# Dealing the side pieces of a block unevenly over its places

### What does this kernel compute?

```python
x = x + attention(layernorm(x), ctx, ctx, Wq, bq, Wk, bk, Wv, bv, Wo, bo)
h = layernorm(x)
q = (h @ Wq).reshape(b, t, 2, H, RET // 2)
sim = einsum('btphn,hkpn->pbthk', q, keys)
sc, ix = top_k(sim, 8)                      # for both halves of the key
scores, pk = top_k(all_sums_of(sc[0], sc[1]), 8)
idx = take_along_axis(ix[0] * 64 + ix[1], pk)
w = silu(einsum('btd,bthkd->bthk', h, down_embed[idx])) * softmax(scores)
experts = einsum('bthk,bthkd->btd', w, up_embed[idx])
mlp = silu(h @ Wg + bg) * (h @ Wu + bu) @ Wd + bd
x = x + mlp + experts
```

### Which lines change?

The credit of a place was one number for the kind of block; it becomes a list, indexed by the place within the block (`at` holds the places of the block dealt so far). In an MLP block the six credits sum to 6.0 as before, in an expert block the four to 3.2 as before. No instruction is added or removed; the pieces keep their order and stand at other places.

```diff
-CREDIT = {MLP: 1.0, EXPERT: 0.8}
+
+CREDIT = {MLP: [0.8, 0.3, 0.8, 1.7, 0.7, 1.7], EXPERT: [0.8, 0.8, 0.0, 1.6]}
 RATE, FIRST_RATE = 1.3, 1.7
...
-                state["spent"] -= (RATE if 0 in ready else FIRST_RATE) * CREDIT[ORDER[n][0]]
+                state["spent"] -= (RATE if 0 in ready else FIRST_RATE) * CREDIT[ORDER[n][0]][len(at)]
                 while state["spent"] < 0.0:
                     state["spent"] += next(beside, 1.0)
```

### Where does the old version spend its time?

The page is one execution under the profiler, slowest core; times in us unless marked ns, Lnnn a source line. Parts: engine busy times, 40 slices in busy tenths (PEclk is TensorE's granted clock), DMA queues, the critical chain, the costliest instruction groups (busy, mean ns, idle before and its releaser), DMA issues.

```text
span 2438.1 us, 30342 instructions
## 1 busy us (share of the span) xinstructions
PE 2305.0 (95%) x10216; PEld 1854.6 (76%) x10216; DVE 1739.9 (71%) x3819; ACT 1080.1 (44%) x1600; POOL 1218.0 (50%) x1105
## 2 busy tenths in 40 slices
PE   6679899999999999999999999999999999999999
PEld 4557778777877778777787778878788777877877
DVE  6697757976599665987469676796658966597334
ACT  2334434454344544454344454444544444354333
POOL 2047841777147731676317763177613774157620
PEclk9889999999999999999999999999999999999999
DMA  3534336653476434885258762697437963278933
GB/s 126 214 100 78 71 100 194 122 82 75 125 193 122 79 77 142 184 147 80 59 175 163 106 83 70 202 131 100 79 108 193 130 77 73 83 126 128 94 117 104
DMA packets 160360, 287.08 MB, mean 118 GB/s; under 512 B 49230, under 2 KB 49230, under 8 KB 156750
## 3 DMA queue, kind: packets, MB, share of 16 engines
q1 hardware_dynamic: 127438, 284.56, 54.5%
q0 software_dynamic: 32768, 0.59, 1.0%
HBM read 239.71 MB, written 45.00 MB: 117 GB/s over the span
## 4 chain that ended last, share of the span: by engine, by line
PE 50%; DVE 25%; POOL 11%; issue 9%; ACT 3%; DMA 1%; ACTq 0%; SPq 0%; DVEq 0%; POOLq 0%
PE bank L365 16%; PE bank L367 16%; PE bank L366 16%; POOL routing L1250 11%; PE bank L362 2%; DVE first0L L970 2%; DVE den L822 2%; DVE first1L L970 1%; DVE mx L811 1%; DVE seen L931 1%; DVE gate L989 1%; DVE share L927 1%; DVE same L917 1%; DVE second1L L976 1%; DVE index L868 1%
## 5 line engine op out<-in xcount | busy, mean ns | idle before, releaser
L1250 POOL DMA_INDIRECT routing<-share,place x1024 | 1118.4, 1092 | 749.4 <-issue 368.9
L365 PE MATMUL bank<-zT,first0H 128*128 128x512 f32 x768 | 308.8, 402 | 28.1 <-DVE first0L L970 16.3
L365 PE MATMUL bank<-zT,first1H 128*128 128x512 f32 x768 | 309.7, 403 | 16.0 <-DVE gate L984 10.8
L366 PE MATMUL bank<-zT,first1H 128*128 128x512 f32 x768 | 304.3, 396 | 0.0
L367 PE MATMUL bank<-zT,first1L 128*128 128x512 f32 x768 | 304.2, 396 | 0.0
L367 PE MATMUL bank<-zT,first0L 128*128 128x512 f32 x768 | 303.8, 396 | 0.0
L366 PE MATMUL bank<-zT,first0H 128*128 128x512 f32 x768 | 303.6, 395 | 0.0
L1174 ACT ACTIVATE hid0H<-gate 128x512 fp32r<-128x512 f32 x128 | 80.8, 631 | 407.3 <-PE bank L367 229.7
L1174 ACT ACTIVATE hid1H<-gate 128x512 fp32r<-128x512 f32 x128 | 80.9, 632 | 361.0 <-PE bank L367 181.8
L1242 POOL TENSOR_TENSOR xt<-xt,bd_row 128x512 f32<-128x512 f32 x32 | 49.4, 1546 | 362.3 <-DVE zn L756 351.1
L365 PE MATMUL bank<-second0H,hid0H 128*128 128x512 f32 x512 | 203.3, 397 | 0.0
(11 more groups left out here) (160 smaller groups left out, 4848.6 us busy)
## 6 DMA issues: line engine op xcount, KB each, us to landing
stage<-in_mlp SPq DMA_DIRECT2D x128, 512.0 KB, 8.2
stage<-in_experts SPq DMA_DIRECT2D x256, 256.0 KB, 3.3
routing<-zero SPq DMA_DIRECT2D x64, 512.0 KB, 4.6
stage<-in_mlp SPq DMA_DIRECT2D x128, 256.0 KB, 7.7
dense<-routing SPq DMA_DIRECT2D x128, 256.0 KB, 3.8
routing<-share,place POOLq DMA_INDIRECT x1024
xt<-in_x SPq DMA_DIRECT2D x32, 256.0 KB, 6.5
plane<-in_wqT SPq DMA_DIRECT2D x8, 1024.0 KB, 7.8
```

Source lines behind the costliest of these rows:

```text
L365: pe.matmul(o, lH, rH, start=start, stop=False)
L366: pe.matmul(o, lH, rL, start=False, stop=False)
L1250: g_.indirect_dma_start(out=table[i], out_offset=bass.IndirectOffsetOnAxis(ap=place[i % 2][:, t, k:k + 1], axis=0), in_=share[i % 2][:, t, ...
```

### How long did it take before?

| what | value |
|---|---|
| median of 3 timed runs | 2444.42 us (2441.91 to 2444.87) |
| the profiled execution's own time | 2439.4 us |
| its span | 2438.1 us |
| PE busy | 2305.0 us, 95% of the span |
| DVE busy | 1739.9 us, 71% |
| POOL busy | 1218.0 us, 50% |
| ACT busy | 1080.1 us, 44% |
| the chain that ended last | PE 50%, DVE 25%, POOL 11%, issue 9% |

### Faster or slower?

Change in run time: +0.53%.

The changed kernel takes 2457.3 us (median of 20 runs, 2443.27 to 2471.45) against 2444.76 us (20 runs, 2439.26 to 2452.62) for the kernel before: ratio 1.0053, 95% interval 1.0040 to 1.0065. It is slower by 0.5%. The profiled execution's own time was 2452.07 us, its span 2450.8 us, 12.7 us above the span before.

The account below looks back on a forecast made before the run. The prediction took TensorE to bound the kernel, with only its waits able to change: about 13 us gained at the products, about 5 us lost in side chains, 8 us less, 2436 us, 8 times in 10 between 2417 and 2457.

Parts of the forecast that it names:

- the side chains: Scores and softmax pieces beside the blocks: fuller places 3 and 5 lengthen 27 waits by 0.2 us each, about 5 us.
- TensorE's waits of some 80 us: TensorE after the start: it waits only some 80 us in all, and only those waits can change.
- The gain that was forecast at the products: MLP blocks: `hide` 0.52 us sooner 16 times, first weights' split 0.26 us sooner 19 times, about 13 us at most.
- The other side: Fuller places: dependent attention pieces land together, some 35 stall TensorE 0.5 us each, 2453 us; slower by over 0.2%: 0.28.

### Why was the prediction wrong?

**The main cause.** The changed kernel is 12.5 us slower (2457.3 against 2444.8 us) because the portion of 2.2 us at place 3 of an MLP block takes in two dependent pieces at once, the first and the second turn of the attention's probabilities (each four transposes on TensorE, a copy on ScalarE and a subtraction on VectorE), in four of eight tiles. With these four pairs alone taken apart by one place and no other piece moved, the changed kernel took 2436.1 us, 21 us less and 0.33% below the kernel before; with the pair alone put together in the kernel before, it took 2466.5 us against 2446.5. A second measurement of the changed kernel, on another chip, is 2452.0 us against 2443.2, so that the gain from taking the pairs apart is 18 to 21 us by the ratios; with uneven credits in the MLP blocks alone it is 13 us. Each pair costs TensorE one unbroken wait of about 2.6 us where it had 0.6 us, and the granted clock fell to half for 3.4 or 6.8 us at each of the four, where it had stayed at full speed: in the profiles 7.9 us of waits and, by an estimate, at most 10 us of clock.

**The step that failed.** The prediction charged the side chains an estimated 0.2 us for each of 27 waits for scores and softmax, about 5 us, because of the fuller places. The measured growth was uneven: the scores' waits grew by 6.9 us, the softmax's shrank by 7.0, and the wait of the turn, which had no term in that sum, grew by 9.5 us, 7.9 of them at the four pairs, 2 us a pair. The 0.2 us had no row under it. The trace of the kernel before had the price of a dependent piece: a copy of 0.59 us on ScalarE and a subtraction of 0.69 us on VectorE, behind whatever splits VectorE still has in its order, against 1.4 us of matmuls that a place puts in between. Two turns in one place lose that 1.4 us.

**The clock was left out.** The prediction said that only TensorE's waits of some 80 us could change, and its sum had no term for the clock. In the profiled executions (1 - clock) x span went from 36.6 to 46.6 us, and by an estimate from the starts of the matmuls those outside the waits took some 9 us longer for it, more than the 7.9 us that all waits grew. The Trainium skill, "TensorE: Matmul & The Clock Gate", section "HAM oscillation — how this bites in real kernels", puts the penalty at half of the time spent at 1.2 GHz. The trace nearly agrees: the stretches at half clock between 250 us and the last microseconds grew from 23.9 to 47.8 us, 12 us by that rule, and about 11 us are found in the matmuls' starts there.

**The gain that was forecast at the products did not come as told.** "About 13 us at most", the largest term of the sum, was to come from VectorE's gating of the hidden block (`hide`) and its split of the first weights standing earlier. Together these waits went from 43.9 to 42.8 us, a gain of 1.1 us, and to 40.1 us with the pairs apart. `hide` did gain (22.4 to 20.8, then 18.9 us), but the first split only changed its buffer (16.3 and 5.2 us became 10.6 and 11.4). The likely reason, which no run tested, is that VectorE is full for longer than a block there: in the kernel before it was busy for 9.6 to 9.9 us of every 10 from 690 to 770 us, where several of these waits lie, and to hand that work out otherwise does not shorten it.

In the sum's own terms: the products gained 1 us in place of 13, the three side chains cost 9 us in place of 5, and the clock cost some 9 us in place of nothing, less some 4 us of short waits.

**What held.** No work was added. The expert credits alone showed no difference (2443.5 us against 2446.5, interval 0.9982 to 1.0005), and the idle time of VectorE ahead of `hide` and of the hidden block's split was filled. With the pairs apart the time is 2436.1 us, a gain of 0.33%, near the forecast 2436 us; but that is luck of the number and not the reason. Of the 7.2 us of its profiled span the listed waits give 3.2, with the softmax's wait 7 us down, which was forecast to grow, and the scores' 7 up. Some 2 us more are in the scores' first matmul of three, whose mean went from 359 to 344 ns over 128 of them; the rest was not traced to a group. The gain comes with the MLP credits: with these alone uneven, and the pairs apart, the kernel took 2435.9 us against 2443.2 for the kernel before, a ratio of 0.9963. Which of the six credits brings it was not tried.

**The other side had been named rightly.** The prediction's strongest way to a slower kernel spoke of pieces that depend on each other landing together (scores, turns, projections), some 35 of them at 0.5 us, 2453 us. It was four of them at 2 us, and the clock. It was given too little weight (0.28 for slower by over 0.2%), since the dealing was not worked out piece by piece, which the source alone allows.

### What carries over to other kernels?

When work is dealt out beside a bottleneck engine by a budget, it matters which pieces share a portion, and not only how large it is: a piece that waits for the answer to its neighbour needs other work of the bottleneck engine between them, and a dealing rule should end the portion there. List where the dependent pairs land before and after such a change; here moving four pieces by one place turned a loss of 0.5% into a gain of 0.3%. And do not add waits up as equals: at each of the four pairs a wait of about 2.6 us cost, beyond its own length, 3.4 or 6.8 us at half clock, while the waits of 0.6 us in their places before left the clock at full speed.

### What did the runs show of the hardware?

The clock reacted to short waits. After TensorE had been busy at 2.4 GHz, single waits of 2.4 to 2.8 us were mostly met by a fall to 1.2 GHz within about a microsecond of their end. In the changed kernel that is so at 188.1, 270.3, 291.0, 868.2, 1430.7 and 1451.1 us, each with 3.4 us at half clock. At 573.9, 1744.3 and 2037.1 us a wait of 2.6 to 2.7 us stood 0.3 to 1.7 us behind another of 1.7 to 2.4 us, and the clock fell too, in the last two already during the second wait and for 6.8 us. Stretches of 10 us around four of these, and around one wait that the clock did not answer (the fourth line):

```profile
269.00:279.00 10.00, 8.74 (x33) 7.28 (x34) 8.52 (x15) 4.40 (x5) 8.47 (x7) 0.83 0.71 185
289.00:299.00 10.00, 8.05 (x32) 6.51 (x33) 4.56 (x6) 4.09 (x7) 7.72 (x8) 0.83 0.31 54
569.00:579.00 10.00, 6.78 (x26) 5.23 (x27) 6.24 (x7) 2.52 (x5) 8.71 (x8) 0.83 0.29 79
845.00:855.00 10.00, 7.35 (x37) 6.07 (x36) 8.70 (x15) 5.07 (x6) 8.02 (x7) 1.00 0.50 180
1428.00:1438.00 10.00, 7.34 (x28) 6.07 (x28) 8.07 (x14) 5.03 (x6) 7.83 (x7) 0.83 0.95 172
```

The fourth line is the exception: a wait of 2.65 us at 849.0 left the clock at full speed, while the same wait (2.66 us) at 1430.7, in the fifth line, was followed by a fall. In the kernel before, too, a wait of 2.35 us at 200.8 left the clock at full speed, and those of 2.45 and 2.57 us at 270.5 and 479.1 were followed by a fall. In these traces a wait of this length made a fall likely and not certain, which fits the spread of times, though no run separates it from other causes: the 20 runs of the changed kernel lie between 2443 us (clock 0.983) and 2471 us (clock 0.977), those of the kernel before within 13 us.

One more thing stood beside the question and was not tried: where GpSimd added a row to the tokens (1.29 us at 570.3), a VectorE subtraction on 128x1024 took 2.72 us at 570.0 in the changed kernel, against 1.22 us elsewhere. In the kernel before it was the softmax's multiplication on 128x1232 that took 3.06 us at 568.2, beside such an addition at 568.7, against 1.44 us elsewhere. That is part of the 5.05 us that TensorE waited for this softmax before, so that part of the fall of the softmax's waits lies in where this coincidence fell.
